# Second attention of a fused transformer kernel: even heads one phase ahead, value projection in 64-column pieces beside the scores, transposes split by row halves

**Trace summary.** One profiled execution on the slowest core, in us unless ns is written; L12 is line 12 of the kernel. 1 busy time (PEld: TensorE's weight loads), 2 busy tenths in 40 slices (PEclk: granted clock), 3 DMA queues, 4 the chain that ended last, 5 costly groups with the idle time before them and its releaser, 6 DMA issues.

```text
span 2232.4 us, 45743 instructions
## 1 busy us (share of the span) xinstructions
PE 2109.0 (94%) x17072; PEld 1593.9 (71%) x17072; DVE 1494.5 (67%) x2529; ACT 1245.9 (56%) x2695; POOL 477.7 (21%) x806
## 2 busy tenths in 40 slices
PE   6999999999999999999999999998899789997797
PEld 4777777787777777778777777775555566665565
DVE  4666676666666667666666666675666668786465
ACT  2555555555555555555555555554665278888665
POOL 3100000100000000010000001003776335555433
PEclk9999999999999999999999999999999789999799
DMA  3000000000000000000000000000000000000000
GB/s 104 4 2 3 4 2 3 2 4 3 2 4 2 4 4 2 3 2 4 3 2 4 2 3 4 1 1 1 1 2 1 1 2 2 2 3 2 2 9 14
DMA packets 58209, 12.17 MB, mean 5 GB/s; under 512 B 55183, under 2 KB 56911, under 8 KB 57807
## 3 DMA queue, kind: packets, MB, share of 16 engines
q1 hardware_dynamic: 58063, 10.15, 2.6%
HBM read 9.09 MB, written 1.05 MB: 5 GB/s over the span
## 4 chain that ended last, share of the span: by engine, by line
PE 70%; POOL 10%; issue 10%; DVE 6%; ACT 4%; SPq 0%; DMA 0%; POOLq 0%; DVEq 0%; ACTq 0%
PE bank L989 21%; PE bank L982 15%; PE bank L984 14%; PE bank L974 7%; PE bank L966 2%; POOL p_sc L839 2%; PE bank L1288 2%; POOL p_sc L751 1%; PE bank L1316 1%; DVE p_max L2390 1%; PE bank L1174 1%; ACT p_sc L1812 1%; DVE p_sum L2395 1%; POOL ln_rstd L733 1%; DVE bank L2418 1%
## 5 line engine op out<-in xcount | busy, mean ns | idle before, releaser
L2034 DVE SCALAR_TENSOR_TENSOR prod_bd<-bank,neg_b,abar 128x450 f32<-128x450 f32 x684 | 468.6, 685 | 441.3 <-PE bank L989 429.3
L1558 ACT ACTIVATE ah_sb<-bank 128x450 f32<-128x450 f32 x684 | 373.8, 546 | 632.3 <-PE bank L984 632.1
L989 PE MATMUL bank<-ah_sb,w_s 128*128 128x450 f32 x1368 | 628.8, 541 | 0.0
L982 PEld LDWEIGHTS bank<-mix,h_sb 128*128 128x128 f32 x2736 | 466.1, 189 | 192.7 <-issue 178.2
L982 PE MATMUL bank<-mix,h_sb 128*128 128x150 f32 x2736 | 581.2, 294 | 0.7 <-ACT h_sb L1554 0.7
L984 PE MATMUL bank<-mix,h_sb 97*128 97x150 f32 x2736 | 574.8, 291 | 0.0
L1554 ACT ACTIVATE h_sb<-bank 128x512 f32<-128x512 f32 (+1 forms) x684 | 406.4, 595 | 65.7 <-PE bank L974 39.4
L984 PEld LDWEIGHTS bank<-mix,h_sb 97*128 97x128 f32 x2736 | 436.5, 190 | 0.0
L974 PE MATMUL bank<-w_hl,y_hl 128*128 128x512 f32 (+1 forms) x684 | 423.8, 620 | 7.2 <-DVE y_hl L2026 7.2
L2043 DVE TENSOR_REDUCE sT<-prod_bd 128x900 f32 (+1 forms) x342 | 372.7, 1090 | 40.6 <-DVE prod_bd L2034 16.2
L599 POOL COPY pT<-p_sc 75x144 f32<-75x144 f32 x172 | 52.0, 330 | 1032.7 <-PE bank L966 1026.7
(11 more groups left out here) (373 smaller groups left out, 2513.2 us busy)
## 6 DMA issues: line engine op xcount, KB each, us to landing
p_sc<-in_x_dram SPq DMA_DIRECT2D x42, 56.2 KB, 2.0
p_sc<-in_x_dram SPq DMA_DIRECT2D x44, 28.1 KB, 2.4
lat_w<-in_lat_w_dram SPq DMA_DIRECT2D x1, 1024.0 KB, 5.1
vw<-in_q_w_dram SPq DMA_DIRECT2D x1, 1024.0 KB, 5.7
out_dram<-hN SPq DMA_DIRECT2D x8, 128.0 KB, 1.9
rows<-in_rows_dram SPq DMA_DIRECT2D x1, 516.0 KB, 3.6
pT<-in_w_blocks_dram SPq DMA_DIRECT2D x1, 512.0 KB
vw<-in_e_w_dram SPq DMA_DIRECT2D x1, 512.0 KB, 5.1
```

Of the source, the lines that this page charges most:

```text
L982: nc.tensor.matmul(ah_ps[pair][:, at:at + 2 * V], h0_sb[:, k % 2, 0, chans], mix[:, 0], start=(q == 0), stop=False, skip_group_check=True)
L989: nc.tensor.matmul(z_ps[pair][:, 0:PAIR_V], w1_s[:], ah_sb[:, pair, :], start=True, stop=True).then_inc(z_done, 1)
L1558: nc.scalar.activation(ah_sb[:, pair, :], ah_ps[pair][:, 0:PAIR_V], ACT.Copy).then_inc(ah_ready, 1)
L2034: vec.scalar_tensor_tensor(prod[:, k % 2, pair].rearrange("p (j v) -> p j v", v=V), z_ps[pair][:, 0:PAIR_V].rearrange("p (j v) -> p j v", ...
```

**Old kernel.**

| what | us |
|---|---|
| median of 3 runs | 2234.64 |
| lowest, highest | 2226.40, 2235.46 |
| profiled execution, its own time | 2234.25 |
| profiled execution, span of the trace | 2232.4 |
| TensorE busy over the span | 2109.0 (94%) |
| VectorE busy | 1494.5 (67%) |
| ScalarE busy | 1245.9 (56%) |
| GpSimd busy | 477.7 (21%) |
| first and last score product of the second attention | 1789.3, 2090.1 |

**Computes.**

```python
q = x @ wq.T                       # 16 heads of 64
k, v = split(x @ wkv.T)            # one head of 64 each
q = rmsnorm(rope(q), q_norm_w); k = rmsnorm(rope(k), k_norm_w)
scores = where(mask, q @ k.T / sqrt(64), -1e30)
attn = softmax(scores, axis=-1)
out = concat_heads(attn @ v) @ wo.T
...
h = layernorm(h + out)
```

**Patch.** The scores of a block are now written in two calls, one for each parity of heads. The even heads' scores, maxima and bias are made one phase ahead of the odd heads'. The value projection is cut into 64-column pieces, each issued behind one head pair's scores, on the row half that those scores do not use. Each 128x128 transpose of weights becomes two transposes of 64 rows, one to each of the two banks. The divide moves to the end of the block's own phase. The copies out on ScalarE, the order of the side work in a phase and the semaphore counts follow. `lag` takes a negative step, so it also gives the next block.

```diff
 # TensorE
-            def scores(c, par, j, first=False):
+            def scores(c, j, h, values=None):
...
+                after(pe, att2_e_ready, 2 * (n - 1) + (h + 1))
...
                 for half in range(2):
-                    for h in range(2):
-                        at = slice(h * SEQ, (h + 1) * SEQ)
-                        mm(score_heads[h][half * SEQ:(half + 1) * SEQ, :], ident_bf[at, at], mask_bf[at, :],
-                           start=True, stop=False, skip_group_check=True)
+                    mm(score_heads[h][half * SEQ:(half + 1) * SEQ, :], ident_bf[at, at], mask_bf[at, :],
+                       start=True, stop=False, skip_group_check=True)
                 for p in range(PAIRS):
                     for half in range(2):
...
+                    if values:
+                        value_part(*values, 1 - h, p)
...
+            def value_part(c, j, r, p):
+                at = slice(r * D, (r + 1) * D)
+                for h in range(2):
+                    ins = mm(values_ps[r][h * SEQ:(h + 1) * SEQ, p * D:(p + 1) * D],
+                             vT2[c % 2][at, (2 * j + r) * SEQ:(2 * j + r + 1) * SEQ], wo_w[at, h, p],
+                             start=(p == 0), stop=(p == PAIRS - 1), skip_group_check=True)
+                if p == PAIRS - 1:
+                    ins.then_inc(vw_done, 1)
+
+            def value_free(c, j, r):
+                n = c * CHUNK_BLOCKS + j
+                if j == 0 and r == 0:
                     pe.wait_ge(vT_ready, c + 1)
...
+                if n > 1:
+                    pe.wait_ge(pT_ready, (n - 2) * 2 + (r + 1))
+
+            def scores_values(c, j, h, values):
+
+                value_free(*values, 1 - h)
+                scores(c, j, h, values)
 
             def weights_T(c, j, values_ps=values_ps, vw_read=1):
...
-                for half in range(2):
-                    if vw_read:
-                        pe.wait_ge(vw_ready, (n + 1) * 2 + half + 1)
-                    for p in range(half * 4, half * 4 + 4):
-                        ins = nc.tensor.transpose(values_ps[half][:, (p % 4) * P:(p % 4 + 1) * P],
-                                                  p_sc[:, j % 2, p * P:(p + 1) * P], ident[:])
-                    ins.then_inc(pT_done, 1)
+                if vw_read:
+                    pe.wait_ge(vw_ready, (n + 2) * 2)
+                pe.sem_inc(pe_gate, 1)
+                for p in range(PAIRS):
+                    for r in range(2):
+                        at = slice(r * SEQ, (r + 1) * SEQ)
+                        ins = nc.tensor.transpose(values_ps[r][:, p * SEQ:(p + 1) * SEQ],
+                                                  p_sc[at, j % 2, p * P:(p + 1) * P], ident[at, at])
+                        if p == PAIRS - 1:
+                            ins.then_inc(pT_done, 1)
...
             def phase(b, j, par, prev, front, more):
-                scores(b, par, j, not prev and j == 0)
+                scores_values(b, j, 1, (b, j))
...
-                value_proj(b, par, j, prev or j >= 2)
...
+                if j < 3 or front:
+                    scores_values(*lag(b, j, -1), 0, (b, j))
...
+                if prev or j >= 1:
+                    weights_T(*lag(b, j, 1))
                 if prev or j >= 2:
                     values_out(*lag(b, j, 2))
...
 # ScalarE
             def phase(b, j, par, prev, front, more):
-                if prev or j >= 2:
-                    copy_pT(*lag(b, j, 2), not prev and j < 4)
...
+                softmax_exp(b, j, 0)
...
-                softmax_exp(b, j, 0)
+                copy_vw(b, j, 0)
...
-                copy_vw(b, j)
...
+                softmax_exp(b, j, 1)
+                copy_vw(b, j, 1)
...
-                softmax_exp(b, j, 1)
...
+                if prev or j >= 1:
+                    copy_pT(*lag(b, j, 1), not prev and j < 3)
...
 # VectorE
             def phase(b, j, par, prev, front, more):
-                scores_max(b, j)
+                scores_max(b, j, 1)
...
+                if j < 3 or front:
+                    scores_max(*lag(b, j, -1), 0)
...
-                if prev or j >= 1:
-                    softmax_sum(*lag(b, j, 1), not prev and j < 3)
...
+                softmax_sum(b, j, not prev and j < 2)
...
 # GpSimd
             def phase(b, j):
-                exp_bias(b, b % 2, j)
+                exp_bias(b, j, 1)
...
+                if b + 1 < CHUNKS or j < 3:
+                    exp_bias(*lag(b, j, -1), 0)
...
-                if b > 0 or j >= 1:
-                    softmax_divide(*lag(b, j, 1))
...
+                softmax_divide(b, j)
```

More of the change, by code:

```diff
@@ L515, in lag @@
         def lag(b, j, back):
-            return (b, j - back) if j >= back else (b - 1, j - back + CHUNK_BLOCKS)
+            return divmod(b * CHUNK_BLOCKS + j - back, CHUNK_BLOCKS)
         def flat(ap):
@@ L810, in heads, with q_root @@
                 return p_sc[:, j % 2].rearrange("p (h s) -> p h s", s=SEQ)
-            def q_root(c, par, steps):
+            def q_root(c, par):
                 pool.wait_ge(q_rms_in, c + 1)
-                for step in steps:
+                for step in range(NEWTON_STEPS):
                     order(pool.tensor_tensor(q_root_t, q_root_y, q_root_y, ALU.mult))
@@ L824, in q_root, with exp_bias @@
                     order.wait()
-                if NEWTON_STEPS - 1 in steps:
-                    pool.tensor_scalar(q_neg2[par], q_rms2[par], -1.0, None, ALU.mult).then_inc(q_rms_out, 1)
-            def exp_bias(c, par, j):
+                pool.tensor_scalar(q_neg2[par], q_rms2[par], -1.0, None, ALU.mult).then_inc(q_rms_out, 1)
+            def exp_bias(c, j, h):
                 if j == 0:
                     pool.wait_ge(q_rms_out, c + 1)
-                for h in range(2):
[L832 to L835, removed]
+                pool.wait_ge(att2_m_ready, (c * CHUNK_BLOCKS + j) * 2 + h + 1)
+                pool.tensor_tensor(heads_of(p_neg[:, j % 2], h), heads_of(p_max[:, j % 2], h),
+                                   heads_of(q_neg2[c % 2][:, j * HEADS:(j + 1) * HEADS], h),
+                                   ALU.mult).then_inc(att2_b_ready, 1)
             def softmax_divide(c, j):
@@ L881, in phase @@
             def phase(b, j):
-                if j == 3 and b + 1 < CHUNKS:
-                    q_root(b + 1, (b + 1) % 2, range(1))
-                exp_bias(b, b % 2, j)
+                exp_bias(b, j, 1)
                 if j == 0 and b > 1:
                     out_norm(b - 2)
+                if j == 2 and b > 0:
+                    out_rows(b - 1)
+                if j == 3 and b + 1 < CHUNKS:
+                    q_root(b + 1, (b + 1) % 2)
+                if b + 1 < CHUNKS or j < 3:
+                    exp_bias(*lag(b, j, -1), 0)
+                if j == 0 and b + 1 < CHUNKS:
+                    key_square(b + 1)
                 if j == 2 and b + 1 < CHUNKS:
                     key_finish(b + 1)
-                if j == 3 and b + 1 < CHUNKS:
-                    q_root(b + 1, (b + 1) % 2, range(1, NEWTON_STEPS))
                 if b == CHUNKS - 1:
@@ L894, in phase @@
                     if j == 3:
+                        gap_power(0)
+                        rows_scale(1)
                         weight_rest(0)
-                        rows_scale(1)
-                if b > 0 or j >= 1:
-                    softmax_divide(*lag(b, j, 1))
[L899 to L906, removed]
+                        weight_low(0)
+                softmax_divide(b, j)
             key_square(0)
@@ L910, in _ @@
             ln_root(ROT_NORMS)
-            q_root(0, 0, range(NEWTON_STEPS))
+            q_root(0, 0)
+            exp_bias(0, 0, 0)
             for b in range(CHUNKS):
@@ L915, in _ @@
             out_norm(CHUNKS - 2)
-            softmax_divide(CHUNKS - 1, CHUNK_BLOCKS - 1)
             def out_scale(b):
@@ L1268, in _ @@
             pe.wait_ge(moe_w_ready, 1)
-            def scores(c, par, j, first=False):
+            def scores(c, j, h, values=None):
                 n = c * CHUNK_BLOCKS + j
-                if j == 0:
+                par = c % 2
+                if j == 0 and h == 0:
                     pe.wait_ge(kT_ready, c + 1)
                     pe.wait_ge(q_sum_ready, (c + 1) * PAIRS)
-                if not first:
-                    pe.wait_ge(att2_e_ready, n)
+                after(pe, att2_e_ready, 2 * (n - 1) + (h + 1))
@@ L1277, in scores @@
                 pe.sem_inc(pe_gate, 1)
+                at = slice(h * SEQ, (h + 1) * SEQ)
                 for half in range(2):
-                    for h in range(2):
-                        at = slice(h * SEQ, (h + 1) * SEQ)
-                        mm(score_heads[h][half * SEQ:(half + 1) * SEQ, :], ident_bf[at, at], mask_bf[at, :],
-                           start=True, stop=False, skip_group_check=True)
+                    mm(score_heads[h][half * SEQ:(half + 1) * SEQ, :], ident_bf[at, at], mask_bf[at, :],
```

(113 more changed lines are left out.)

**After the run.** Change in run time: +0.33%.

The changed kernel took 2239.09 us (median of 10 runs, 2236.18 to 2242.18) against 2230.97 us of the kernel before (10 runs). The ratio is 1.0033, with a 95% interval from 1.0021 to 1.0046: slower by a third of a per cent, where 2210 us were forecast.

What follows compares the result with a forecast made beforehand. A serial loop closely above TensorE's and ScalarE's work was taken to bound a phase; 28 full phases saving 0.7 us each (20 us) plus about 5 us in the last four gave about 25 us: 2210 us, range 2196 to 2232.

Steps and rivals of the forecast that it cites:

- with some hand-offs left a phase of 8.4 us: Second attention: TensorE's 8.1 us and ScalarE's 8.0 us of work plus remaining hand-offs give 8.4 us a phase, from 9.10.
- the loop between the engines: Second attention: serial chain of transposes, scores, maxima, sums and the 1.91 us divide, 9.10 us a phase.
- the last four phases: End of the second attention, TensorE busy 24.82 of 40 us: earlier even heads save 1 to 2 us each, about 5.
- The prices on TensorE: Per phase: transposes fall from 1.09 us by about 0.45, masks add about 0.2, value pieces cost about 1 like the projection.
- the masks: TensorE's scores: masks written for two row halves one after the other, about 0.2 us more a phase.
- The other side: Pieces not running beside scores add about 1.9 us a phase on TensorE: about 2257 us; slower by over 0.5%: chance 0.09.
- The rival that the pieces cost the time: Follow-up experiments' rival: TensorE's 2048 more matmul instructions and doubled masks set the pace; no chance given.

**Why the prediction was wrong.**

The forecast was 2210 us, 25 us less than before; the kernel took 2239.09, 8 us more than the 2230.97 measured beside it.

**The step that failed** is "with some hand-offs left a phase of 8.4 us". It put 0.3 us on top of TensorE's 8.1 us of work for all waits that would be left once the divide and the maxima were off the loop between the engines. Between the fifth and the 27th block a phase of the changed kernel took 10.28 us on the mean (226.05 us for 22), against 9.34 before. The main cause of the slowdown is one call that the change did not move along. On TensorE the product of weights and values went behind the transposes. On VectorE `take_out`, the addition that takes a finished chunk out and needs that product once a chunk, stayed ahead of the second rope (the rotation of queries that TensorE needs next), and the change put the block's sums between the two. VectorE stands up to 2.4 us in each of six chunks, TensorE then 2.40 us for the rope, and its clock is at half for 7 to 10 microseconds. One such phase takes 14.39 us. With `take_out` moved behind the rope, and nothing else, it took 8.23 us and the kernel 2201.91 us, against 2233.3 of the kernel before measured beside it. What the sums between `take_out` and the rope (1.22 us, and 0.25 for the reciprocal) add to TensorE's wait was not measured apart. The wait was to be seen without a run: both calls stand in the `phase` functions of their engines. The forecast followed the waits of its loop, and not this one.

**The lower clock had no place in the sum.** With ten useless matmuls in TensorE's gap the changed kernel took 2220.15 us instead of 2239.09, although VectorE waited as long. So some 19 of the 37 us between the changed kernel and the one with `take_out` moved came from the clock. In the Trainium skill the page "TensorE: Matmul & The Clock Gate", Part 1 (The HAM clock gate), says that the array's clock is halved by default and that activity releases it. The trace agrees, with 1.00 ahead of the gap, 0.50 to 0.52 in the two windows of 4 us behind it, though TensorE was busy all through them, and 1.00 behind the gap when it is filled.

**The loop was read rightly.** The forecast was that a phase goes from 9.10 to 8.4 us when the transposes no longer wait for the divide. In the kernel before they stood for it, 8.5 us in 100; in the changed kernel they no longer do. With `take_out` moved, the 20 phases from the fifth to the 25th block took 172.57 us (1843.46 to 2016.03), 8.63 each, against 187.19 (1848.65 to 2035.84) and 9.36 before: 0.73 us saved a phase, where 0.7 was forecast. Both lengths lie about 0.25 us above the forecast's, which was read from one phase of the shortest kind (the four of a chunk mostly take about 9.1, 9.1, 9.3 and 9.7 us); in the difference this cancels. From the 27th block to the last even the changed kernel gained 7.7 us, where about 5 were forecast for the last four phases. The changed kernel with `take_out` moved is 31.4 us faster than the kernel before, where 25 were forecast for the change as it stood.

**The prices on TensorE were nearly right.** The split transposes take 0.71 us instead of 1.09, a gain of 0.38 where 0.45 was put down. From their first mask to the start of the next work the two calls of scores with pieces take 1.27 us each (1914.07 to 1915.34 with `take_out` moved), 2.54 together. Taken the same way, the scores took 1.27 us before (1924.00 to 1925.27) and the projection 1.02 (1917.30 to 1918.32):

```profile
1917.30 1.09 PE L1303 MATMUL bank<-wo_w,prod_bd 64*64 64x512 f32 x8
1918.32 1.10 PE L1383 MATMUL bank<-head_of,q_sq 128*64 128x2 f32 x32
...
1924.00 0.41 PE L1281 MATMUL bank<-mask_bf,ident_bf 64*64 64x512 bf16 x4
...
1925.27 0.50 PE L1369 MATMUL bank<-xT_hl,q_wh 128*128 128x512 f32 x1
```

That is 0.25 us more a phase, where 0.2 was put down for the masks.

**The other side came true by another way than the one named.** The forecast's way to a slower kernel was that the pieces would not run beside the scores, at 2257 us, with 1.9 us more a phase. They do run beside them: 0.25 us more. The page "TensorEngine Tiling (Array Packing)" of the Trainium skill, Overview and Key Properties, says that the array can be split into four independent tiles of 64x64 that work at the same time. The 1.27 us a call agree.

**The rival that the pieces cost the time** falls with two runs. With all pieces kept and `take_out` moved the kernel is 1.4% faster than before (2201.91 against 2233.3 us), and TensorE's busy time is 2102.7 us, less than the 2109.0 before. With no pieces, and only the product put behind the transposes in the kernel before, it is 1.0% slower (2255.33 against 2233.3 us).

**What to carry to other kernels.**

When a change moves a call in one engine's program, look up who waits for its result, and where that wait stands in the other engine's program; a wait that comes once in four phases can undo what all four gain. Look also at what the change puts behind such a wait, here the sums. Put a wait for a late result behind the work that others wait for. When TensorE stands for some microseconds, look at the granted clock of the stretch behind it too: here that cost as much as the wait.

**What the runs showed of the hardware.**

Added work made a kernel faster: ten 512-column matmuls in a gap of 2.40 us, 2.57 us of TensorE's time in each of six chunks, took 18.9 us off. With the product of weights and values put ahead of the transposes, TensorE stood 0.9 us at the longest for the same rope, and the granted clock stayed at 1.00; after 2.40 us it fell to 0.50, in each of six chunks. No limit can be read from this: in the kernel before, the same wait of 1.65 us for the divide, once in each of six chunks, was followed by some 3 us at 0.50 in two of them (ahead of the transposes at 1828.50 and 1978.54 us) and by 1.00 in the other four. Why the clock stayed low for 7 to 10 microseconds of steady work behind the longer wait no run here shows.
